# A vision tower on one core: gate and up of the 64-channel shared block as one 128-column stationary

**Profile.** One profiled execution on the slowest core, in us unless ns is written; L12 is line 12 of the kernel. 1 busy time (PEld: TensorE's weight loads), 2 busy tenths in 40 slices (PEclk: granted clock), 3 DMA queues, 4 the chain that ended last, 5 costly groups with the idle time before them and its releaser, 6 DMA issues.

```text
span 128.7 us, 2576 instructions
## 1 busy us (share of the span) xinstructions
PE 114.3 (89%) x862; PEld 104.0 (81%) x862; DVE 80.3 (62%) x227; ACT 58.4 (45%) x146; POOL 80.0 (62%) x115
## 2 busy tenths in 40 slices
PE   6659968999999999879989859997949999999990
PEld 2359948987987889768879759996949999999990
DVE  0046998447233967697596983247999685856432
ACT  4000843726558051477558642438263645343220
POOL 5003778471998748457458974345999797955250
PEclk9999999999999999999999999999995999999997
DMA  4999978000046500000050002874422320000004
GB/s 124 275 369 414 423 228 370 0 5 0 3 127 206 163 0 5 0 0 0 0 163 0 8 0 64 238 234 155 110 68 89 117 76 3 0 0 0 5 3 141
DMA packets 5529, 13.47 MB, mean 105 GB/s; under 512 B 779, under 2 KB 1788, under 8 KB 5388
## 3 DMA queue, kind: packets, MB, share of 16 engines
q1 hardware_dynamic: 5516, 13.31, 31.2%
HBM read 12.81 MB, written 0.49 MB: 103 GB/s over the span
## 4 chain that ended last, share of the span: by engine, by line
PE 61%; DVE 11%; ACT 7%; POOL 7%; issue 5%; DMA 5%; SPq 2%; DVEq 0%; ACTq 0%
PE ps L360 27%; PE ps L570 17%; PE ps L385 6%; DMA patch_sb<-in_patches 5%; PE ps L465 3%; POOL down_lo L845 3%; POOL hid_lo L845 2%; PE ps L401 2%; PE ps L448 2%; ACT sig_g L716 2%; DVE wide L1134 1%; PE ps L485 1%; ACT moe_hi L689 1%; PE ps L556 1%; POOL moe_lo L845 1%
## 5 line engine op out<-in xcount | busy, mean ns | idle before, releaser
L360 PE MATMUL ps<-x1T,moe_hi 128*128 128x256 f32 (+3 forms) x168 | 40.5, 309 | 1.4 <-DVE wide L1134 0.8
L360 PE MATMUL ps<-x1T,moe_lo 128*128 128x256 f32 (+3 forms) x112 | 33.0, 303 | 0.0
L845 POOL TENSOR_TENSOR hid_lo<-xw_raw,hid_hi 128x256 fp32r<-128x256 f32 (+3 forms) x28 | 24.8, 894 | 11.6 <-ACT hid_hi L731 11.6
L360 PEld LDWEIGHTS ps<-x1T,moe_hi 128*128 128x128 f32 (+1 forms) x168 | 29.0, 189 | 2.5 <-issue 1.3
L1134 DVE SCALAR_TENSOR_TENSOR wide<-ps,small_sb,sig_g 128x256 f32<-128x256 f32 (+3 forms) x28 | 14.5, 522 | 17.7 <-ACT sig_g L716 17.6
L570 PE MATMUL ps<-down_hi,hid_hi 128*128 128x192 f32 (+2 forms) x70 | 19.2, 275 | 2.5 <-POOL hid_lo L845 2.5
L360 PEld LDWEIGHTS ps<-x1T,moe_lo 128*128 128x128 f32 (+1 forms) x112 | 21.2, 190 | 0.1
L845 POOL TENSOR_TENSOR moe_lo<-moe_raw,moe_hi 128x512 fp32r<-128x512 f32 (+1 forms) x14 | 17.3, 1250 | 5.3 <-ACT moe_hi L689 5.3
L731 ACT ACTIVATE hid_hi<-xw_raw 128x256 fp32r<-128x256 f32 (+3 forms) x28 | 12.5, 447 | 16.2 <-DVE xw_raw L1162 15.2
L570 PE MATMUL ps<-down_lo,hid_hi 128*128 128x192 f32 (+2 forms) x70 | 19.2, 274 | 0.0
L570 PE MATMUL ps<-down_hi,hid_lo 128*128 128x192 f32 (+2 forms) x70 | 19.2, 274 | 0.0
(11 more groups left out here) (117 smaller groups left out, 206.0 us busy)
## 6 DMA issues: line engine op xcount, KB each, us to landing
moe_raw<-in_moe_w SPq DMA_DIRECT2D x7, 512.0 KB, 3.5
patch_sb<-in_down_w SPq DMA_DIRECT2D x1, 1344.0 KB, 5.9
patch_sb<-in_patches SPq DMA_DIRECT2D x3, 384.0 KB, 6.3
patch_sb<-c_dram SPq DMA_DIRECT2D x4, 222.0 KB, 2.9
xw_raw<-in_x_w SPq DMA_DIRECT2D x1, 592.0 KB, 7.6
patch_sb<-c_dram SPq DMA_DIRECT2D x4, 148.0 KB, 3.4
xw_hi<-c_dram SPq DMA_DIRECT2D x4, 148.0 KB, 3.3
patch_sb<-in_patch_w SPq DMA_DIRECT2D x2, 288.0 KB, 3.8
```

What stands on the lines that cost most here:

```text
L360: last = pe.matmul(o, a, b, start=(i == 0), stop=(i == len(terms) - 1))
L845: pool.tensor_tensor(o, x, hi.bitcast(f32), ALU.subtract).then_inc(done, 1)
```

**Timings so far.**

| quantity | before |
|---|---|
| median of 3 runs | 131.19 us (130.47 to 131.72) |
| the profiled execution: its time, its span | 130.56 us, 128.7 us |
| TensorE products (PE) busy | 114.3 us, 89% of the span |
| VectorE (DVE) busy | 80.3 us, 62% |
| GpSimd (POOL) busy | 80.0 us, 62% |
| ScalarE (ACT) busy | 58.4 us, 45% |
| mean granted clock of TensorE | 0.981 |
| chain that ended last: PE, DVE, ACT, POOL | 61%, 11%, 7%, 7% |

**Computes.**

```python
def layernorm(x): (x - mean) / sqrt(var + 1e-5)              # over the last axis

h = concat(cls, patches(x) @ W + b + pos)                     # 16 images x 37 tokens x 192
h = h + attention(layernorm(h))                               # 12 heads, L1-normalised q and k, no softmax
x = layernorm(h).reshape(592, 192)

scores = sigmoid(x @ router_w.T + router_b)                   # 16 experts in 4 groups
s = scores + corr_bias
keep the 2 best of 4 groups (by the sum of their two best s), then the 4 best experts
w = scores of those / (their sum + 1e-20) * 2.5               # c: w spread over the 16 experts

he  = silu(x @ gWg[e] + gbg[e]) * (x @ gWu[e] + gbu[e])       # 96 wide, each expert
moe = sum over e of c[:, e] * (he @ gWd[e] + gbd[e])
hs  = silu(x @ sWg + sbg) * (x @ sWu + sbu)                   # shared expert, 192 wide
out = h + moe + hs @ sWd + sbd
```

**Change tried.** For the 64-channel block the high and low halves of the weights are stored with the gate and up columns side by side (128 columns for each half of the contraction). The five gate products and five up products of units 1 and 6 become five products with a 128-column stationary, so gate lands in rows 0 to 63 and up in rows 64 to 127 of the gate bank. ScalarE copies the up rows to rows 0 to 63 of a buffer in SBUF, after the sigmoid, and VectorE multiplies from there. Unit 6 is taken out of the units whose product with up GpSimd makes. The waits are renumbered to suit: a gate two units later also waits for the new copy, and the up bank of units 1 and 6 stays unused.

```diff
--- before.py
+++ after.py
@@ -71,7 +71,8 @@
 WEIGHED += sorted((u for u in range(NU) if UNITS[u][0] >= SHARED_MB), key=lambda u: UNITS[u])
 N_SHARED_UNITS = 2 * SHARED_MB
 FIRST_OF, LAST_OF = ([WEIGHED.index(UNITS.index((m, j))) for m in range(MB)] for j in range(2))
-BY_POOL = list(range(6, 13))
+HALF_UNITS = [u for u in range(NU) if rows_of(UNITS[u][0]) == 64]
+BY_POOL = [u for u in range(6, 13) if u not in HALF_UNITS]
 
 SCORES_AT, CHOOSE_AT, SUMS_AT, WEIGHTS_AT = 7, 9, 10, 10
 FIRST_SPLITS = 6
@@ -81,6 +82,11 @@
 SPLIT_AT.update({2 * m - SPLIT_AHEAD: m for m in range(8, MB)})
 DOWN_CHUNKS = [0, 3, 7, 10]
 DOWN_SPLIT_AT = {14: 2, 16: 3}
+
+
+def ups(u):
+
+    return u + 1 - sum(h <= u for h in HALF_UNITS)
 
 
 def by_vector(u):
@@ -211,6 +217,7 @@
 
         sig_g = sb("sig_g", [128, S_SLOTS, PART_MAX])
         up_b = sb("up_b", [128, UP_SLOTS, PART_MAX])
+        up_half = kv_tok[0:64, 0:len(HALF_UNITS), 0:PART_MAX]
 
         hid = xw_raw[:, :, :].rearrange("p i n -> p (i n)")[:, 0:H_SLOTS * PART_MAX]
         hid = hid.rearrange("p (s t) -> p s t", t=PART_MAX)
@@ -218,6 +225,12 @@
         hid_lo = sb("hid_lo", [128, BLOCK_SLOTS, T], f32r)
 
         ps = ctx.enter_context(nc.psum_tensor("ps", [128, 8, 512], f32))
+
+        def sides_first(w, m, together=False):
+
+            if rows_of(m) == 128:
+                return w
+            return w.rearrange("p (k g c) -> p g k c" if together else "p (g k c) -> p g k c", g=2, k=2)
 
         def col(name):
             a, b = COLS[name]
@@ -271,6 +284,7 @@
         s_sig, s_gated, s_prod, s_hid = sem("s_sig"), sem("s_gated"), sem("s_prod"), sem("s_hid")
         s_hid_hi, s_hid_lo = sem("s_hid_hi"), sem("s_hid_lo")
         s_up_copied, s_prod_pool = sem("s_up_copied"), sem("s_prod_pool")
+        s_half_up = sem("s_half_up")
         s_block_down = sem("s_block_down")
         s_down, s_out_tok = sem("s_down"), sem("s_out_tok")
         s_stored = sem("s_stored")
@@ -525,15 +539,31 @@
                     pe.wait_ge(s_xT, 2 * NT)
                 if u >= 2:
                     pe.wait_ge(s_gated, u - 1)
-                hidden(u, 0, 0, s_gate)
+                if u - 2 in HALF_UNITS:
+                    pe.wait_ge(s_half_up, HALF_UNITS.index(u - 2) + 1)
+                if u in HALF_UNITS:
+                    gate_and_up(u)
+                else:
+                    hidden(u, 0, 0, s_gate)
+
+            def gate_and_up(u):
+
+                m, j = UNITS[u]
+                a, n = PARTS[j]
+                hi, lo = moe_hi[:, m % MOE_SLOTS, :], moe_lo[:, m % MOE_SLOTS, :]
+                product(ps[:, u % 2, 0:n], [hi[:, 0:128], hi[:, 128:256]], [lo[:, 0:128], lo[:, 128:256]],
+                        lambda i: x2T[:, i, a:a + n]).then_inc(s_gate, 1)
 
             def up(u):
-                if u >= 2:
-
-                    if u - 2 in BY_POOL:
-                        pe.wait_ge(s_up_copied, BY_POOL.index(u - 2) + 1)
+                if u in HALF_UNITS:
+                    return
+                before = u - 4 if u - 2 in HALF_UNITS else u - 2
+                if before >= 0:
+
+                    if before in BY_POOL:
+                        pe.wait_ge(s_up_copied, BY_POOL.index(before) + 1)
                     else:
-                        pe.wait_ge(s_prod, by_vector(u - 2))
+                        pe.wait_ge(s_prod, by_vector(before))
                 hidden(u, 2, 2, s_up)
 
             def turn_combine():
@@ -684,9 +714,14 @@
                 act.wait_ge(s_moe_in[c % RAW_SLOTS], 16 * (c // RAW_SLOTS + 1))
                 if m >= MOE_SLOTS:
 
-                    act.wait_ge(s_up, 1 + max(u for u in range(NU) if UNITS[u][0] == m - MOE_SLOTS))
+                    last = max(u for u in range(NU) if UNITS[u][0] == m - MOE_SLOTS)
+                    if last in HALF_UNITS:
+                        act.wait_ge(s_gate, last + 1)
+                    else:
+                        act.wait_ge(s_up, ups(last))
                 a = 512 * (m % CHUNK)
-                act.activation(moe_hi[:, m % MOE_SLOTS, 0:w], moe_raw[:, c % RAW_SLOTS, a:a + w], ACT.Copy).then_inc(s_moe_hi, 1)
+                act.activation(sides_first(moe_hi[:, m % MOE_SLOTS, 0:w], m, True),
+                               sides_first(moe_raw[:, c % RAW_SLOTS, a:a + w], m), ACT.Copy).then_inc(s_moe_hi, 1)
 
             def copy_q(j):
                 for m in range(2):
@@ -731,11 +766,17 @@
                 act.activation(hid_hi[0:r, m % BLOCK_SLOTS, a:a + n], hid[0:r, w % H_SLOTS, 0:n],
                                ACT.Copy).then_inc(s_hid_hi, 1)
 
+            def copy_half(u):
+
+                n, i = PARTS[UNITS[u][1]][1], HALF_UNITS.index(u)
+                act.wait_ge(s_gate, u + 1)
+                act.activation(up_half[:, i, 0:n], ps[64:128, u % 2, 0:n], ACT.Copy).then_inc(s_half_up, 1)
+
             def copy_up(u):
 
                 m, j = UNITS[u]
                 n, r, i = PARTS[j][1], rows_of(m), BY_POOL.index(u)
-                act.wait_ge(s_up, u + 1)
+                act.wait_ge(s_up, ups(u))
                 if i >= UP_SLOTS:
                     act.wait_ge(s_prod_pool, i - UP_SLOTS + 1)
                 act.activation(up_b[0:r, i % UP_SLOTS, 0:n], ps[0:r, 2 + u % 2, 0:n], ACT.Identity,
@@ -796,6 +837,7 @@
             high_of(7)
             sigmoid(0)
             sigmoid(1)
+            copy_half(1)
             take_xT(7)
             high_of(8)
             sigmoid(2)
@@ -808,6 +850,8 @@
                         high_hid(w)
                 if 3 <= step < NU:
                     sigmoid(step)
+                    if step in HALF_UNITS:
+                        copy_half(step)
                     if step in BY_POOL:
                         copy_up(step)
                 if step == ROUTE_AT - 1:
@@ -848,8 +892,9 @@
                 c = m // CHUNK
                 w = 4 * rows_of(m)
                 pool.wait_ge(s_moe_hi, m + 1)
-                low(moe_lo[:, m % MOE_SLOTS, 0:w], moe_raw[:, c % RAW_SLOTS, 512 * (m % CHUNK):512 * (m % CHUNK) + w],
-                    moe_hi[:, m % MOE_SLOTS, 0:w], s_moe_lo)
+                low(sides_first(moe_lo[:, m % MOE_SLOTS, 0:w], m, True),
+                    sides_first(moe_raw[:, c % RAW_SLOTS, 512 * (m % CHUNK):512 * (m % CHUNK) + w], m),
+                    sides_first(moe_hi[:, m % MOE_SLOTS, 0:w], m, True), s_moe_lo)
 
             def root_of(t):
                 n = TILES[t % NT][1]
@@ -1139,9 +1184,14 @@
 
                 m, j = UNITS[u]
                 n, r = PARTS[j][1], rows_of(m)
-                dve.wait_ge(s_up, u + 1)
+                if u in HALF_UNITS:
+                    dve.wait_ge(s_half_up, HALF_UNITS.index(u) + 1)
+                    up_from = up_half[:, HALF_UNITS.index(u), 0:n]
+                else:
+                    dve.wait_ge(s_up, ups(u))
+                    up_from = ps[0:r, 2 + u % 2, 0:n]
                 dve.wait_ge(s_gated, u + 1)
-                dve.scalar_tensor_tensor(out=prod[0:r, u % T_SLOTS, 0:n], in0=ps[0:r, 2 + u % 2, 0:n],
+                dve.scalar_tensor_tensor(out=prod[0:r, u % T_SLOTS, 0:n], in0=up_from,
                                          scalar=col("up_b")[0:r, m:m + 1], in1=prod[0:r, u % T_SLOTS, 0:n],
                                          op0=ALU.add, op1=ALU.mult).then_inc(s_prod, 1)
```

**Effect.** Change in run time: +1.1%.

The changed kernel took 131.81 us (median of 22 runs, 130.16 to 133.8) against 131.03 us before (22 runs, 128.48 to 133.18), a ratio of 1.011 with a 95% interval of 1.006 to 1.016; the medians themselves lie 0.78 us apart, 0.6%. The number cannot be read without TensorE's clock: a run's time goes with its mean granted clock in steps, and the ratio compares runs near the fastest of each kernel, of which the kernel before had some at about 129 us and the changed one none.

| mean granted clock of the run | before, median us (runs) | changed, median us (runs) |
|---|---|---|
| 0.99 to 1.00 | 129.6 (4) | none |
| 0.979 to 0.987 | 130.36 (19) | 130.64 (8) |
| 0.968 to 0.974 | 131.76 (26) | 132.14 (17) |
| 0.955 to 0.961 | 133.07 (9) | 133.58 (3) |

The account below looks back on a forecast made before the run. The prediction took the path through VectorE, layer norm then routing, to bound the kernel. It added 0.57 us for VectorE's product to 131.19 us, with nearly nothing gained from spared products: 131.8 us, range 130.5 to 133.2.

Parts of the forecast that it names:

- The spared products earn nothing: Units 1 and 6 on TensorE: 0.86 and 0.92 us of products spared, turned into idling in waits for VectorE.
- VectorE's added product delays the score copy: Unit 6's product with up, 0.57 us on VectorE ahead of the score copy, starts the routing chain 0.5 to 0.57 us later.
- The delay is handed on whole to the combine weights: Routing chain to down products: delayed VectorE releases TensorE's waits, so the total grows by 0.57 us.
- A growing wait may bring the clock down: TensorE's 0.66 us wait grows to about 2 us; possible clock loss, mostly but not all vanishing in the 1.54 us wait.
- a faster kernel: Shifted waits around 90 to 95 us remove the low-clock stretch behind them: about 129.6 us; faster by over 1%, chance 0.08.
- the term of 0.57 us: VectorE's product of unit 6 with up, ahead of the score copy: 0.57 us added to 131.19 us.

**Why the number held and the reason did not.**

**The main cause.** The changed kernel does not lose 1.1% to its own instructions. Most of that figure is the mix of clocks in the runs that were compared. One step down in mean granted clock costs about 1.3 us (medians of the kernel before: 130.36, 131.76 and 133.07 us), and the kernel before had four of 22 runs at 129.45 us or less in that comparison, the changed one none. At the same granted clock the change costs 0.27 us (0.12 to 0.42, and less certain than that, as two chips are mixed in it). The traces show the same. The two profiled executions differ by 2.8 us, and 2.19 us of it are there before VectorE's product of unit 0 with up, which the change leaves alone: the changed kernel's execution had two stretches at the lower clock ahead of it, both before the first changed product, the other none. A second execution of each kernel had its falls in the same places, near 47 and 98 us; these two differ by 0.28 us, of which 0.19 us lie between that product and the combine weights. What is fixed is 0.14 to 0.17 us on that path through VectorE, of which 0.08 us belong to the moved product and 0.06 to 0.08 us to the wider stationary.

**The spared products earn nothing: right.** The forecast was that TensorE, with ten products less, runs ahead into waits for VectorE. After the merge its wait for the product of unit 0 was 0.58 us (0.57 before), the wait before the transpose ahead of it 0.80 us (0.36), and the wait for the gated product of unit 7 1.29 us (0.66). With the ten products put back as idle work, the path from the gated product of unit 6 to the combine weights was 11.46 us, against 11.45 us without them.

**VectorE's added product delays the score copy: right, and a little larger.** The copy came 1.15 us behind the start of unit 6's gated product, 0.48 us before: 0.67 us for a forecast of 0.5 to 0.57 us. The added product reads the gated one, which took 0.56 us, and it started 0.66 us behind the gated one's start. In the kernel before, the score copy started 0.48 us behind that start, before the gated product had ended. ScalarE's copy was in time, as forecast: it ended at 66.88 us, the product began at 67.17 us.

**The delay is handed on whole to the combine weights: wrong.** This is the step that failed: a routing chain that starts 0.5 to 0.57 us later was to end as much later. GpSimd's product of unit 6 was taken to cost VectorE nothing, being on another engine. In the kernel before it ran from 64.75 to 65.77 us, and VectorE's first sum of pairs of scores, which reads two operands from SBUF as GpSimd's product does, took 0.79 us in its shadow and ended at 65.82 us. Without that product it takes 0.20 us. So 0.59 of the 0.67 us comes back at once, and 0.08 us reach the combine weights. The product moved alone, with gate and up left apart, gave the same 0.08 us; the merge with the product left on GpSimd gave 0.01 us, with the wait on the addition one step earlier (0.83 us for 0.24 us). The Trainium skill, "SBUF — State Buffer", section "Who interferes with whom", says that a VectorE instruction with two SBUF inputs contends with a GpSimd instruction that reads SBUF. The traces agree in that VectorE's operation took 0.79 and 0.83 us while GpSimd's product ran and 0.20 and 0.24 us in the kernels without it. But not every overlap costs VectorE: in the kernel before, the addition ahead of the sum started at 64.76 us, by the profile 0.01 us behind GpSimd's product, and took its usual 0.24 us; there GpSimd's product took 1.02 us, for 0.90 us with the merge.

**Where the product stands is what counts.** With the product moved behind the group scores and nothing else altered, the path to the combine weights fell from 11.45 to 11.03 us. It did not fall by the whole 0.66 us, because the moved product then held up GpSimd's group masks (0.61 us for 0.37 us).

**Left out of the sum: the weight load.** Unit 6's gate products took 0.99 us in the chain, 0.92 us before. Their first product took 0.42 us for 0.37 us, and its weight load 0.19 us with 128 columns for 0.13 us with 64; that this load is what shows, because it follows transposes and not products of the same kind, fits the numbers but was not tried alone. The forecast had the same time for both.

**A growing wait may bring the clock down: not shown.** The wait of 0.66 us for the gated product of unit 7 was to grow to about 2 us. It grew to 1.29 us, as that product came hardly later: TensorE went on 3.88 us behind the start of unit 6's gated product, 3.81 us before. Behind this wait the granted clock stayed at 1.00. What differed most between executions were falls near 20 and 50 us, before the first changed product: the kernel before had none in one trace and one in another, the changed kernel two and one. Each of the eight traces has one more fall, behind the combine weights. In the four where TensorE has its full work it comes near 97 us. In the four where the ten products are spared it comes twice near 77 us, at the wait of 1.54 or 1.55 us for the combine weights, and twice near 98 us; the changed kernel's two executions, with the same wait, show one of each. So the change may move that fall, but in no trace did it bring one more, and from the combine weights to the end all eight took 53.38 to 53.59 us. Nor did the late fall go away in any trace, as a faster kernel would have needed. Whether the share of runs at 0.974 or less differs a little (35 of 58 before, 20 of 28 changed) these runs do not settle.

**The total.** The forecast was 131.19 + 0.57, about 131.8 us, and 131.81 us was measured, 0.78 us over the kernel before. The agreement is partly luck: the term of 0.57 us should have been 0.14 to 0.17 us, and the runs that came out slower by clock filled the gap.

**What stays open.** Why one execution has two early falls of the clock and another none is not known. Between the fixed 0.14 to 0.17 us and the 0.27 us at equal clock lies a wait of 0.3 us on a small VectorE operation of the layer norm, which started 0.05 us ahead of a GpSimd subtraction and yet in some traces ended only with it (0.52 us for 0.20 us). It appeared in one of two traces of the changed kernel and in one more with the merge, two of five in all, and in none of three traces without the merge. Whether the change makes it more frequent is not shown, and so the 0.10 to 0.13 us left at equal clock are not accounted for; they lie within the uncertainty of that figure. Nor is the comparison at equal clock finer than this: with the product moved alone the kernel came out 0.15 us faster than before (three runs, 0.00 to 0.29), though its path is 0.07 us longer.

**What to carry to other kernels.**

Before work is moved between VectorE and GpSimd, look at what the other engine does in those very microseconds: an operation that takes four times its usual time and ends with one of the neighbour's is paying for it, and moving the neighbour's work gives that back. Cut traces at rows that both kernels have and compare the pieces: all but one on the path here repeated to 0.02 us, while whole executions differed by 3 us with the clock. Compare runs at the same granted clock before a ratio of 1% is put down to a change, and look whether the clock fell before or after the first instruction that was changed.

**What the runs showed of the hardware.**

Executions of one program on one core differed in where the clock fell: near 20 us, near 50 us and once late, and a run's time goes in steps of about 1.3 us with it (0.8 us between the first two groups). In the eight traces the mean granted clock goes with the number of falls: one fall at 0.981 and 0.983, two at 0.968 to 0.974, three at 0.961. A VectorE operation of 80 single elements waited out a GpSimd operation that started 0.05 us behind it in two executions (0.52 and 0.53 us) and did not in others at the same distance (0.20 us).
